# Convolution stage: the residual sum on GpSimd, and VectorE's slot in another order

## The diff under test

The residual sum moves from VectorE to GpSimd, alone in its stream. `newton` and `mish` get two buffers, `y` four. ScalarE and VectorE work further ahead: in slot g, `turn_out`, exp, `cap` and the three activations of `inverse` are those of pair g+2, `reciprocal`, ratio and `product` those of g+1, `statistics` that of g, `turn_in` that of g+4. VectorE's slot becomes `turn_out`, `reciprocal`, `cap`, `turn_in`, `product`, `statistics`. GpSimd's sum of pair g waits for the product of g (slot g-1), for the statistics of g-2 and for the store of g-2.

```diff
@@ -313,7 +313,7 @@
                 def lsem(name):
                     return local.enter_context(nc.semaphore(name))
 
-                X_BUFS = 8
+                X_BUFS, Y_BUFS = 8, 4
                 TURNS = GROUPS // X_BUFS
                 LINES = 2 * STRIPS
                 LINE = H // PHASES
@@ -330,13 +330,13 @@
                 xb = lsb("conv_x", [P, X_BUFS, 4, W])
                 xn = lsb("conv_xn", [P, 2, 4, STRIPS * STEP + SQUARE - STEP])
                 turned = lsb("turned", [P, 2, LINES, LINE + 2])
-                y = lsb("conv_y", [P, 2, 4 * STRIPS, SQUARE])
+                y = lsb("conv_y", [P, Y_BUFS, 4 * STRIPS, SQUARE])
                 ex = lsb("ex", [P, 4, WIDE])
                 square = lsb("square_1", [P, 4, WIDE])
                 log = lsb("log", [P, 4, WIDE])
                 inv = lsb("inv_den", [P, 4, WIDE])
-                newton = lsb("newton", [P, 4, WIDE])
-                mish = lsb("mish", [P, 4, WIDE])
+                newton = lsb("newton", [P, 2, 4, WIDE])
+                mish = lsb("mish", [P, 2, 4, WIDE])
                 x1 = lsb("x1", [P, 2, 4, W])
                 one = lsb("one", [P, 1])
                 const_in, band_done, padded = lsem("const_in"), lsem("band_done"), lsem("padded")
@@ -349,7 +349,7 @@
                 stored = [lsem(f"stored{k}") for k in range(2)]
 
                 LOADED = 16 * PHASES
-                T_AHEAD, Y_AHEAD, CONV_AHEAD = 2, 2, 2
+                T_AHEAD, Y_AHEAD, CONV_AHEAD, STATS_AHEAD, MISH_AHEAD, X1_AHEAD = 2, 2, 2, 2, 4, 2
 
                 with nc.Block() as block:
                     @block.sync
@@ -401,7 +401,7 @@
                             sp.dma_start(xb[SQUARE * r:SQUARE * (r + 1), k], of).then_inc(x_in[k], 16)
 
                     def store(g, k):
-                        sp.wait_ge(x1_done, g + 1)
+                        sp.wait_ge(x1_done, X1_AHEAD + g + 1)
                         for r in range(PHASES):
                             sp.dma_start(x1_r[bass.ds(g, 1), r].rearrange("o i a w -> (o i) a w"),
                                          x1[SQUARE * r:SQUARE * (r + 1), k % 2]).then_inc(stored[k % 2], 16)
@@ -424,7 +424,7 @@
                 MOST = float(np.exp(20.0))
 
                 def strips(t):
-                    return t[:].rearrange("p a (l j) -> p (a l) j", j=STEP)
+                    return t.rearrange("p a (l j) -> p (a l) j", j=STEP)
 
                 def read_strips(t, which):
 
@@ -454,7 +454,7 @@
 
                     def exponent(g, k):
                         act.wait_ge(y_done, Y_AHEAD + g + 1)
-                        nc.scalar.activation(strips(ex), y[:, k % 2, :, 0:STEP], ACT.Exp).then_inc(exp_done, 1)
+                        nc.scalar.activation(strips(ex[:]), y[:, k % Y_BUFS, :, 0:STEP], ACT.Exp).then_inc(exp_done, 1)
 
                     def inverse(g):
                         act.wait_ge(cap_done, g + 1)
@@ -467,9 +467,10 @@
                         nc.scalar.activation(inv[:].rearrange(flat), log[:].rearrange(flat), ACT.Exp, scale=-1.0
                                              ).then_inc(inv_done, 1)
 
-                    def ratio(g):
+                    def ratio(g, k):
                         act.wait_ge(recip_done, g + 1)
-                        nc.scalar.activation(newton[:].rearrange(flat), newton[:].rearrange(flat), ACT.Identity,
+                        t = newton[:, k % 2].rearrange(flat)
+                        nc.scalar.activation(t, t, ACT.Identity,
                                              bias=one[:, 0:1], scale=2.0).then_inc(ratio_done, 1)
 
                     act.preload_act_table_set("natural_log_exp_and_others")
@@ -477,22 +478,44 @@
                         normalise(0, k)
                     exponent(0, 0)
                     inverse(0)
-                    ratio(0)
+                    exponent(1, 1)
+                    ratio(0, 0)
+                    inverse(1)
+                    normalise(0, 4)
 
                     def turn(i, last):
                         for k in range(X_BUFS):
                             g = X_BUFS * i + k
+                            if not last or k + 2 < X_BUFS:
+                                exponent(g + 2, k + 2)
                             if not last or k + 1 < X_BUFS:
-                                exponent(g + 1, k + 1)
-                            if not last or k + 4 < X_BUFS:
-                                normalise(i, k + 4)
-                            if not last or k + 1 < X_BUFS:
-                                inverse(g + 1)
-                                ratio(g + 1)
+                                ratio(g + 1, k + 1)
+                            if not last or k + 2 < X_BUFS:
+                                inverse(g + 2)
+                            if not last or k + 5 < X_BUFS:
+                                normalise(i, k + 5)
 
                     with act.Fori(0, TURNS - 1) as i:
                         turn(i, False)
                     turn(TURNS - 1, True)
+
+                @block.gpsimd
+                def _(pool):
+                    pool.sem_inc(mish_done, MISH_AHEAD)
+                    pool.sem_inc(stats_done, STATS_AHEAD)
+                    pool.sem_inc(x1_done, X1_AHEAD)
+
+                    def residual(i, k):
+                        g = X_BUFS * i + k
+                        pool.wait_ge(mish_done, MISH_AHEAD + g + 1)
+                        pool.wait_ge(stats_done, g + 1)
+                        pool.wait_ge(stored[k % 2], LOADED * (X_BUFS // 2) * i + LOADED * (k // 2) + LOADED)
+                        nc.gpsimd.tensor_tensor(x1[:, k % 2], xb[:, k], mish[:, k % 2, :, 0:W], ALU.add
+                                                ).then_inc(x1_done, 1)
+
+                    with pool.Fori(0, TURNS) as i:
+                        for k in range(X_BUFS):
+                            residual(i, k)
 
                 PER_BANK = 512 // LINE
 
@@ -528,9 +551,10 @@
 
                     def turn_out(g, k):
                         dve.wait_ge(conv_done, CONV_AHEAD + g + 1)
+                        dve.wait_ge(mish_done, MISH_AHEAD + g + 1 - Y_BUFS)
                         first = 4 * (k % 2)
                         nc.vector.transpose(
-                            y[:, k % 2].rearrange("p (a l) j -> p l a j", a=4),
+                            y[:, k % Y_BUFS].rearrange("p (a l) j -> p l a j", a=4),
                             banks[:, first:first + 3, :].rearrange("p b n -> p (b n)")[:, 0:LINES * LINE].rearrange(
                                 "p (l a i) -> p l a i", a=4, i=SQUARE)).then_inc(y_done, 1)
 
@@ -539,10 +563,11 @@
                         nc.vector.tensor_scalar(ex[:].rearrange(flat), ex[:].rearrange(flat), MOST, None,
                                                 ALU.min).then_inc(cap_done, 1)
 
-                    def reciprocal(g):
-
-                        e, r, t = (b[:].rearrange(flat) for b in (square, inv, newton))
+                    def reciprocal(g, k):
+
+                        e, r, t = (b.rearrange(flat) for b in (square[:], inv[:], newton[:, k % 2]))
                         dve.wait_ge(inv_done, g + 1)
+                        dve.wait_ge(mish_done, MISH_AHEAD + g - 1)
                         nc.vector.scalar_tensor_tensor(t, e, 1.0, r, ALU.add, ALU.mult).then_inc(newton_done, 1)
                         dve.wait_ge(newton_done, g + 1)
                         nc.vector.scalar_tensor_tensor(t, t, 2.0, r, ALU.subtract, ALU.mult).then_inc(recip_done, 1)
@@ -550,42 +575,42 @@
                     def product(g, k):
                         dve.wait_ge(ratio_done, g + 1)
                         dve.wait_ge(y_done, Y_AHEAD + g + 1)
-                        nc.vector.tensor_tensor(strips(mish), strips(newton), y[:, k % 2, :, 0:STEP], ALU.mult
-                                                ).then_inc(mish_done, 1)
-
-                    def residual(i, k):
-                        g = X_BUFS * i + k
-                        dve.wait_ge(mish_done, g + 1)
-                        dve.wait_ge(stored[k % 2], LOADED * (X_BUFS // 2) * i + LOADED * (k // 2) + LOADED)
-                        nc.vector.tensor_tensor(x1[:, k % 2], xb[:, k], mish[:, :, 0:W], ALU.add).then_inc(x1_done, 1)
+                        dve.wait_ge(x1_done, g + 1)
+                        nc.vector.tensor_tensor(strips(mish[:, k % 2]), strips(newton[:, k % 2]), y[:, k % Y_BUFS, :, 0:STEP],
+                                                ALU.mult).then_inc(mish_done, 1)
 
                     def statistics(g, k):
-                        dve.wait_ge(x1_done, g + 1)
+                        dve.wait_ge(x1_done, X1_AHEAD + g + 1)
                         for c in range(2):
-                            nc.vector.bn_stats(moments[:, bass.ds(2 * g + c, 1), :].rearrange("p o s -> p (o s)"),
-                                               x1[:, k % 2, 2 * c:2 * c + 2].rearrange("p s w -> p (s w)"))
```

(31 more changed lines are left out.)

## What the kernel has to compute

```python
def reference(x, L0_conv_kernel, L1_conv_W1, L1_conv_W2):
    x = x + conv(_gn(x), L0_conv_kernel)          # the stage that is changed
    x = x + texture_gate(_gn(x), W1, W2)          # co-occurrence features, a small MLP, a gate
    return x

def conv(x, kernel):
    w = jnp.tile(jnp.flip(kernel, axis=(0, 1))[None, None], (64, 1, 1, 1))
    y = lax.conv_general_dilated(x, w, window_strides=(1, 1), padding='SAME', feature_group_count=64)
    return y * jnp.tanh(jax.nn.softplus(y))       # Mish

def _gn(v, G=32, eps=1e-5):                       # a group is a pair of channels of one image
    ...
    return ((g - m) / jnp.sqrt(s + eps)).reshape(v.shape)
```

## Baseline

| what | value |
|---|---|
| time before, median of 3 runs | 27189.79 us (27186.19 to 27192.89) |
| the profiled execution | 27188.64 us, its span 27186.9 us |
| span of the convolution stage, by the first and last `residual` | 788.3 to 5718.1 us |
| VectorE busy from 2000 to 4000 us | 1958.29 of 2000 us |
| ScalarE busy in the same stretch | 1377.84 us |
| TensorE busy in the same stretch, at a granted clock of 0.92 | 1539.29 us |
| GpSimd busy in the same stretch | 0.00 us |
| share of the DMA engines in the same stretch | 0.41 |

### One profiled run, no edit

The page is one execution under the profiler, slowest core; times in us unless marked ns, Lnnn a source line. Parts: engine busy times, 40 slices in busy tenths (PEclk is TensorE's granted clock), DMA queues, the critical chain, the costliest instruction groups (busy, mean ns, idle before and its releaser), DMA issues. The chain is left out here.

```text
span 27186.9 us, 1209686 instructions
## 1 busy us (share of the span) xinstructions
PE 23560.0 (87%) x543866; PEld 21518.4 (79%) x543866; DVE 19823.8 (73%) x31392; ACT 18761.2 (69%) x20488; POOL 3.4 (0%) x6
## 2 busy tenths in 40 slices
PE   0677777789999999999999999999999999999900
PEld 0333333369999999999999999999999999999900
DVE  9999999986666766666666666666666766667622
ACT  0666666667777777777777777777777777777633
POOL 0000000000000000000000000000000000000000
PEclk9999999999999999999999999999999999999955
DMA  9444444410000000000000000000000000000099
GB/s 383 109 109 108 109 109 108 109 52 20 20 21 20 21 20 20 21 20 21 20 20 21 20 20 20 20 21 20 20 21 20 21 20 20 21 20 21 17 385 405
DMA packets 1283266, 1749.51 MB, mean 64 GB/s; under 512 B 99888, under 2 KB 754608, under 8 KB 1278896
## 3 DMA queue, kind: packets, MB, share of 16 engines
q1 hardware_dynamic: 1278896, 1678.02, 19.1%
HBM read 1074.17 MB, written 536.87 MB: 59 GB/s over the span
## 5 line engine op out<-in xcount | busy, mean ns | idle before, releaser
L756 PE MATMUL banks<-block_code,low_code 128*128 128x80 fp8e4 x524288 | 18998.1, 202 | 324.2 <-issue 288.0
L756 PEld LDWEIGHTS banks<-block_code,low_code 128*128 128x128 fp8e4 x524288 | 18883.2, 100 | 389.4 <-issue 389.4
L722 ACT ACTIVATE block_code<-comb,plus 128x1024 f32<-128x1024 uint8 x10240 | 10866.3, 1137 | 5011.8 <-PE banks L756 5009.9
L876 DVE TENSOR_SCALAR low_code<-comb 128x1024 f32<-128x1024 uint8 x16384 | 10049.5, 689 | 2560.8 <-PE banks L756 2560.8
L510 PE MATMUL banks<-turned,band 128*128 128x512 f32 (+1 forms) x9216 | 3803.2, 571 | 1168.3 <-DVE turned L526 1168.0
L510 PEld LDWEIGHTS banks<-turned,band 128*128 128x128 f32 x9216 | 1838.7, 204 | 3134.0 <-issue 2076.4
L850 DVE TENSOR_TENSOR comb<-centre,near 128x1024 int16<-128x1024 int16 x2048 | 1420.9, 694 | 3267.9 <-ACT unseen L727 3263.3
L727 ACT ACTIVATE unseen<-comb,limit 128x1024 bf16<-128x1024 uint8 x2048 | 2320.2, 1133 | 0.0
L472 ACT ACTIVATE newton<-newton,one 128x1040 f32<-128x1040 f32 x512 | 594.9, 1162 | 1367.4 <-DVE newton L548 1367.4
L710 ACT ACTIVATE unseen_range<-pair_x,limit 128x1024 bf16<-128x1024 f32 x1024 | 1167.8, 1141 | 70.3
L1183 ACT ACTIVATE out_y<-out_x,out_shift,out_scale 128x512 f32<-128x512 f32 x512 | 416.6, 814 | 915.2 <-DMA out_x<-x_dram 915.2
(11 more groups left out here) (104 smaller groups left out, 8778.9 us busy)
## 6 DMA issues: line engine op xcount, KB each, us to landing
stat_x<-in_x_dram SPq DMA_DIRECT2D x512, 512.0 KB, 9.2
conv_x<-in_x_dram SPq DMA_DIRECT2D x2048, 128.0 KB, 2.9
x_dram<-x SPq DMA_DIRECT2D x2048, 128.0 KB, 2.3
pair_x<-x_dram SPq DMA_DIRECT2D x512, 512.0 KB, 3.3
out_x<-x_dram SPq DMA_DIRECT2D x512, 512.0 KB, 8.6
out_dram<-out_y SPq DMA_DIRECT2D x512, 512.0 KB, 7.9
near<-near SPq DMA_DIRECT2D x512, 127.0 KB
by_col<-const_by_col SPq DMA_DIRECT2D x1, 112.0 KB, 2.1
```

The source lines that it names most:

```text
L722: ins = nc.scalar.activation(block_code[:, a % 2, :, m, :], high, ACT.Identity, bias=plus[:, m:m + 1], scale=float(by))
L756: ins = nc.tensor.matmul(ps[2 * (a % 2) + c][:, 0:BLOCK_COLS], low_bytes[:, a % 2, c * QUADS + i, :], block_bytes[:, a % 2, c * QUADS + i, :],
L876: ins = nc.vector.tensor_scalar(low_code[:, a % 2, :, m, :], comb_bytes(a % 2, 0), float(by), float(add), ALU.mult, ALU.add)
```

## On the chip

The edit saved 2.8% of the run time.

| what | before | after |
|---|---|---|
| median of the runs | 27189.32 us | 26432.76 us (26430.74 to 26434.63) |
| ratio | 1 | 0.9722, 95% interval 0.9709 to 0.9734 |
| convolution stage, first to last residual sum | 788.3 to 5718.1, 4929.8 us | 787.8 to 4962.0, 4174.2 us |
| distance of VectorE's slots | 9.65 us | 8.17 us |
| granted clock of TensorE from 2000 to 4000 us | 0.92 | 1.00 |

The kernel is 756.6 us faster, and the convolution stage alone is 755.6 us shorter: nothing else moved. The forecast was 26530 us with 26470 to 26720, so the gain was larger than the range allowed, by 37 us.

The account below looks back on a forecast made before the run. VectorE was taken to bound the convolution stage. Removing the sum saves 701 us, giving 26489 us; about 40 us of contention makes the forecast 26530 us, with 26470 to 26720 for 8 times in 10.

Parts of the forecast that it names:

- That VectorE bounds the stage, and that ScalarE and TensorE still fit: Convolution stage: VectorE's slot 9.65 us, 8.28 after the change; ScalarE needs about 6.9 us, TensorE a mean of 7.4.
- That the sum's leaving is worth 1.37 us a slot, 701 us in all: VectorE's slot, from the sum's start to the statistics' start: 1.37 us leaves, wait included; 512 x 1.37 = 701 us less.
- that nothing else in the slot would shorten: Rest of VectorE's slot: without the sum, 8.28 us of the 9.65 us is left.
- 40 us for contention: GpSimd's sum, about 2.6 us, may hold up the Newton step by 0 to 0.3 us, middle 0.08, 40 us in all.
- 2.64 us of cover: Statistics and turn_out, 1.20 + 1.44 us, beside which GpSimd's sum runs before it meets the Newton step.
- The strongest way to the other side: GpSimd's sum takes 4.6 us, blocks the Newton step for 2.0 us; slot 10.25 us, time 27500 us; slower 0.03.

## Looking back

### Why the prediction was right in direction and too small

**The main cause of the gain.** VectorE sets the time of the convolution stage, and its slot fell from 9.65 to 8.17 us for each of 512 image pairs; 512 x 1.48 = 758 us, against 756.6 measured (27189.3 to 26432.8 us). Most of it, 582 us, is the residual sum that VectorE no longer runs, hidden on GpSimd; the rest is waits that the new order hides. The runs split the gain into three parts that add up to it:

| step | time us | gain us | per slot us |
|---|---|---|---|
| before | 27189.1 | | |
| new order, the sum on VectorE directly ahead of its statistics | 27135.0 | 54.1 | 0.11 |
| the same, six instructions between the sum and its statistics | 27014.2 | 120.8 | 0.24 |
| the sum on GpSimd (the change) | 26432.8 | 581.5 | 1.14 |

**That VectorE bounds the stage, and that ScalarE and TensorE still fit: right.** After the change VectorE is busy 1991.6 of 2000 us with no marked wait, ScalarE 1628.2 and TensorE 1641.6.

**That the sum's leaving is worth 1.37 us a slot, 701 us in all: right in size.** The prediction took the distance from the start of the sum to the start of the statistics in the old slot. The last two steps of the table are that distance in two parts, 1.14 us of work and 0.24 us of a wait between two neighbours of which one reads the other's result; together they measured 702 us.

**The step that failed: that nothing else in the slot would shorten.** The prediction left the remaining 8.28 us as they were. The slot became 8.17. In the old order the cap followed the product and stood behind ScalarE's exp: the cap started 0.03 us after exp ended, 1.21 us after the product. The trace marks no idle time there, because consecutive instructions of VectorE overlap by about 0.08 us in it, and a wait that only uses up this overlap looks like full work. The exp still follows `turn_out` in the new order, but two Newton steps now stand ahead of the cap, which starts 1.22 us after exp has ended (4003.39 to 4004.61); and what now follows the product, the statistics, starts 1.12 us after it. A run with the cap again directly behind the product, but exp long ended, also showed 1.12 us and was no slower (27009.7 against 27014.2 us): it was the wait. Its 0.09 us make 46 of the first step's 54 us; the rest is spread over differences of 0.01 us.

**The term that was too large: 40 us for contention.** The prediction let GpSimd's sum last about 2.6 us and hold up the Newton step by 0 to 0.3 us. The sum took 2.37 us, started 0.23 us after the product's end, and ended as the step began; the step's median is 1198 ns, 1200 before. The term is zero, and in part by luck: the prediction counted 2.64 us of cover, but from the product's shown end to the Newton step's start it was 2.53 (4007.85 to 4010.38), and it fitted because the sum was shorter than assumed too. With 2.6 us it would have ended about 0.3 us behind the step's start, an estimate from these rows. Without these 40 us and with the 54 the forecast would have been 26436 us. The range's lower end, 26470, left only 19 us below the sum of 26489, as if the slot could hold no wait that isn't marked.

**The mechanism behind that term is real, and the order avoids it.** When GpSimd's sum was made to start one `turn_out` later, so that it met the Newton steps, the kernel took 27468.3 us: the sum waited 0.83 us for the first step, and the second step took 3.27 us and not 1.24. By the rule of the Trainium skill, SBUF — State Buffer, section "Who interferes with whom", a VectorE instruction with two SBUF inputs and a GpSimd instruction that reads SBUF exclude each other for the whole instruction, and whichever comes first has the way. The trace agrees, in both directions. The same section of the Trainium skill also lets an instruction with at most one SBUF input, outside the two-port modes, run free of GpSimd; the trace agrees for the transpose from PSUM (1.50 us beside the sum, 1.51 before) and for the statistics (1.28 and 1.28).

**The strongest way to the other side named the wrong condition.** It asked for a sum of 4.6 us. A sum of 2.37 us is enough where it stands badly: the old order with nothing but the sum moved to GpSimd took 27744.5 us, 555 us more than before. There the statistics follow in the same slot and VectorE waits 2.37 us for the result. The prediction had the statistics read a sum made a slot earlier, so its direction stood.

### What to carry to other kernels

Moving work to a second engine paid here only where its result was asked for a slot later and where it ran beside instructions that don't exclude it. The same offload gained 582 us so placed. It lost 555 us where the result was asked for in the same slot, and 454 us (27014.2 to 27468.3) where it met the Newton steps. Learn a slot's waits from the distances between starts, compared with the distance behind the same instruction elsewhere, not from the marked idle time alone, and look whether another engine's end stands within some hundredths of a microsecond of a start. Put something between an instruction and the one that reads its result: that alone gave 121 us here.

### What the runs showed of the hardware

- GpSimd's sum of two 128x1024 float32 operands took 2.37 us, 1.9 times VectorE's 1.22. By the Trainium skill, GPSIMD Engine Reference, section "3.1 Elementwise — side-by-side cycle accounting", 2048 elements take 4497 ns; half of that, an estimate, is 2.25 us, and the trace has 5% more.
- It starts 0.14 to 0.23 us after the shown end of the VectorE instruction that it waits for (4001.71 to 4001.85 behind `turn_out` when it was made to start later, 4006.25 to 4006.41 behind the product in the old order, 4007.85 to 4008.08 in the new one).
- An instruction with one SBUF operand holds GpSimd up as well if it is the cap, a float32 `tensor_scalar` of 128x1040 in 0.70 us: beside it the sum took 2.77 us, 0.40 over its 2.37, where the two overlap for 0.55 us in the rows. When the sum was made to start later, beside the first Newton step, the overlap was 0.99 us (4001.85 to 4002.84) and the excess 0.83. So in both cases the sum loses the overlap less about 0.15 us. The Trainium skill, SBUF — State Buffer, section "Who interferes with whom", counts `tensor_scalar` among those that can use the shared ports; the trace agrees.
- TensorE's granted clock was higher in the changed kernel, and no row of VectorE is marked as waiting for TensorE in the three stretches below. From 2000 to 4000 us (busy us of PE, PEld, DVE, ACT, POOL, then the granted clock), the kernel before, the changed kernel, and the old order with the sum on GpSimd alone:

```profile
2000.00:4000.00 2000.00, 1539.29 (x3730) 743.94 (x3729) 1958.29 (x1865) 1377.84 (x1243) 0.00 (x0) 0.92 0.41 109
```

```profile
2000.00:4000.00 2000.00, 1641.63 (x4405) 812.59 (x4404) 1991.59 (x1958) 1628.19 (x1468) 578.18 (x245) 1.00 0.49 129
```

```profile
2000.00:4000.00 2000.00, 1490.82 (x3358) 708.65 (x3356) 1548.71 (x1492) 1241.01 (x1120) 521.84 (x187) 0.86 0.37 98
```

  1.00 is the level of 2.4 GHz throughout; 0.92 and 0.86 are means with stretches at 1.2 GHz between. One of these is in the kernel before: after 2.94 us without a matmul, from 4012.97 to 4015.91, the clock was 0.57 from 4016 to 4020 and the 18 matmuls of the pair took 8.40 us. Behind 1.57 us without one, the pair before had taken 6.71 us at 1.00. The length of the pause does not decide it alone: with the sum beside the Newton steps TensorE paused for 3.42 to 3.58 us between pairs that took 6.71 us each from 4008 to 4055 us, and the mean over the same 2000 us was 0.91. Whether the clock would have cost time had TensorE been the bound was not tried.
